# A mixture-of-experts and attention kernel on one core: where the experts' gates are ranked, turned, stored and broadcast, and a loop written out

## The chip, the cores and the metric

One core of one Trainium2 chip. The metric is the device time in microseconds of one launch. The kernel before takes 3795.6 us, the median of three runs (3795.21, 3795.62 and 3795.60).

## What is computed

For x of 4 x 2048 tokens of 256 features, with xn the layer norm of x, the output is x + attention(xn) + experts(xn). The part that the change touches is the experts:

```python
logits = xn @ routing_W.T + expert_bias          # 8 experts
activation = sqrt(softplus(logits))
top_vals, top_idx = top_k(activation, 2)         # the lower index wins a tie
combine = sum(one_hot(top_idx) * top_vals)       # 8 gates a token, 6 of them 0
hdn = silu(xn @ rW1[e] + rb1[e])                 # hidden layer of 128 an expert
routed = sum_e combine[e] * (hdn @ rW2[e] + rb2[e])
shared = silu(xn @ sW1 + sb1) @ sW2 + sb2
```

The attention has 16 heads of 16 features; its scores add a plain dot product and a product of normalised "helical" projections.

## The kernel before

Three stages run one after the other: `tokens` (to about 640 us), `attention` (to about 3714 us) and `project`. Matrix products that must be exact are made of float32 values split into a rounded high part and a low rest, three matmuls a product (`exact`, L347).

**Tokens** works on 16 tiles of 512 tokens: 4 batches (`batch`) of 4 tiles (`j`). Each engine has its own program, and semaphores order them. Batches 0 and 3 are written out; batches 1 and 2 are one hardware loop on every engine (`Fori`, L211, L249, L328, L437, L623). Tile 7 is the last of the loop's first pass. A tile goes like this.

- TensorE (L384 to L434): q projections (`project_qk`), the four value and router projections (into `ps_v`, each of which waits for VectorE to have taken the one two before, L405), k projections, then the second layer of the tile before (`bias` and `second_layer` for the four 128-token blocks `s`, 27 matmuls of 256 columns each and one for the bias), with `turn_gate` ahead of the last block (L419), then the first layer of nine experts (`e`, six matmuls of 512 columns each, into two banks in turn, so that expert e waits for silu e - 2, L426), with the transposes of the next x after e = 4.
- VectorE (L539 to L620): takes values and logits (L478, L480), works out softplus, ends the low parts of the hidden layer of the tile before (`low_hid`), takes the low parts of q (`low_qk`), then waits for GpSimd's root (L580), ranks the eight activations of each token (L583 to L588, five operations), makes the gates (L591), low parts of k, layer-norm sums of the next x (`means`), adds y (`take_y`), splits the turned gates (`split_gate`), normalises the next x, then weighs each expert's hidden values by the broadcast gates (`weigh_hid`, L500). It weighs experts 1 to 3, takes the low part of the next x (`low_xt`, L466), and then weighs one and takes the low part of one in turn (L618).
- GpSimd (L242): the square root of softplus as a power, L243, and the layer norm's 1/sigma.
- ScalarE (L296 to L325): rounded parts of q and k, exp and ln, then a copy of the turned gates (`copy_gate_t`, L281), silu 0 and its rounding (L287, L294), silu 1 to 4, the rounded part of the next x (L257), and the other silus and roundings in turn.
- SyncE (L178 to L208) issues all transfers, in order: x two tiles ahead, q, k and v out to DRAM, the gates out to `GS` (L200), a wait for that store, the gates back in as a broadcast to 128 partitions in two parts of four experts (L203, 1.05 MB each), in batch 0 four stores of the attention weights (L160), then the y of the tile before (L150).

`ps_v` holds the turned gates until `split_gate` has read them; the next tile's projections wait for that (L402, L403). In tile 0 the turn and the copy come later in TensorE's and ScalarE's order (L431, L318), and VectorE splits the second layer's weights between ranking's inputs and ranking (`split_w2`, L578).

**Attention** turns, once for each of 64 heads, a column of maxima with a matmul by the identity (`turn_maxima`, L981), ahead of the weighted sum of values (`weigh`, L932: four matmuls side by side in four column groups).

Of the kernel before, what the change touches and what calls it, by code (L numbers as in the profile page):

```python
# [51 lines left out]
def tokens(nc, a):  # L52

    with ExitStack() as ctx:
        sem = lambda name: ctx.enter_context(nc.semaphore(name))
        sb = lambda name, shape, dt=F32: ctx.enter_context(nc.sbuf_tensor("sb_" + name, shape, dt))
        RING = 6
        GB = B2_ROWS
# [64 lines left out]
        gate_out, gate_in = sem("gate_out"), [sem("gate_in0"), sem("gate_in1")]  # L123
# [7 lines left out]
        LATE_IN = 5 * 16  # L131
        LATE_LOWS = 3
        QK_OUT = 8 * 16
        T = B * TILES

        with nc.Block() as block:

            @block.sync
            def _(sp):
# [35 lines left out]
                sp.dma_start(a["earlier_sb"][:, :], a["earlier"].partition_broadcast(P)).then_inc(late_in, 16)  # L175
                sp.dma_start(low_row[:, :], a["low_row"]).then_inc(hel_in, 16)

                def batch(b, first, last):  # L178
                    for j in range(TILES):
# [31 lines left out]
                with sp.Fori(1, B - 1) as b:  # L211
# [9 lines left out]
            def _(pool):  # L221
# [27 lines left out]
                with pool.Fori(1, B - 1) as b:  # L249
                    batch(b, False)  # L250
# [3 lines left out]
            def _(act):  # L254
# [15 lines left out]
                act.wait_ge(bias_in, 32)  # L270
# [25 lines left out]
                def batch(b, first, last):  # L296
                    for j in range(TILES):
# [16 lines left out]
                        round_hid(t, j, 0)  # L314
                        for e in range(1, 5):
# [12 lines left out]
                with act.Fori(1, B - 1) as b:  # L328
# [4 lines left out]
            def _(pe):  # L333
# [36 lines left out]
                def second_layer(t, s):  # L370
# [13 lines left out]
                def batch(b, first, last):  # L384
                    for j in range(TILES):
# [51 lines left out]
                with pe.Fori(1, B - 1) as b:  # L437
# [7 lines left out]
            def _(dve):  # L445
# [50 lines left out]
                def weigh_hid(t, j, e):  # L496
                    dve.wait_ge(silu_done, t * NX + e + 1)
                    dve.wait_ge(gate_in[(e - 1) // 4], (t + 1) * 16)
# [38 lines left out]
                dve.wait_ge(bias_in, 32)  # L537

                def batch(b, first, last):  # L539
                    for j in range(TILES):  # L540
# [30 lines left out]
                        if not (first and j == 0):  # L571
                            low_hid(t - 1, j - 1, NX - 1)
                        low_qk(t, 0)
# [5 lines left out]

                        dve.wait_ge(active_ready, t + 1)  # L580
                        mine = active[:, :, :].rearrange("p s (e o) -> p s e o", o=1).broadcast_to([P, SUB, NE, NE])
                        other = active[:, :, :].rearrange("p s (o e) -> p s o e", o=1).broadcast_to([P, SUB, NE, NE])
                        dve.tensor_tensor(above[:, :, :, :], other, mine, ALU.is_gt)  # L583
# [796 lines left out]
```

## Time and profile before

| | |
|---|---|
| median of three runs | 3795.6 us |
| the profiled execution | 3792.73 us |
| its span, first to last instruction | 3790.6 us |
| mean granted TensorE clock | 0.989 |
| TensorE busy | 3687.7 us (97%) |
| VectorE busy | 2840.3 us (75%) |
| ScalarE busy | 2590.3 us (68%) |
| GpSimd busy | 115.7 us (3%) |

The profile is of one execution. Times inside it count from the first instruction. PE is TensorE's matmuls, PEld its weight loads, DVE VectorE, ACT ScalarE, POOL GpSimd, SP SyncE; a q behind an engine is its sequencer, which issues transfers. Matmuls are pipelined: the length of one is longer than the distance to the next. A wait is idle time of an engine, put down to what ended it; "issue" is idle time for which the profile shows no cause.

### The profile page before, as it was taken

What the parts mean: (1) busy time and instruction counts of PE and PEld (TensorE: products, weight loads), DVE (VectorE), ACT (ScalarE), POOL (GpSimd) and SP (SyncE); (2) the same over time, 40 slices, a digit from 0 to 9 for tenths busy, and PEclk for the clock granted to TensorE, in tenths of its full rate; (3) what the DMA queues carried; (4) which work ended last, traced back from release to release, by engine and by line L of the source; (5) the groups of instructions that cost most, each with busy time, mean ns of one, the idle gap of its engine ahead of it and who ended that gap; (6) DMA issues with size and microseconds to landing.
All of it is one profiled execution on the core that took longest, in us unless ns stands there. A gap on an engine that the chain in (4) does not pass through costs nothing. (4 is left out here: it accounts for less than half of the span.)

```text
span 3790.6 us, 62221 instructions
## 1 busy us (share of the span) xinstructions
PE 3687.7 (97%) x21474; PEld 2650.2 (70%) x21474; DVE 2840.3 (75%) x3875; ACT 2590.3 (68%) x2796; POOL 115.7 (3%) x62
## 2 busy tenths in 40 slices
PE   7999997899999999999999999999999999999997
PEld 6888886566666666666666666666666666666665
DVE  6766665777777777777777777777777777777753
ACT  4454544677777777777777777777777777777770
POOL 1212120000000000000000000000000000000000
PEclk9999998899999999999999999999999999999999
DMA  7654544655555555555555555555555555555556
GB/s 216 199 159 142 165 142 123 122 112 111 111 111 111 111 111 111 111 111 111 111 111 111 111 111 111 111 111 111 111 111 111 111 111 111 111 111 111 111 125 213
DMA packets 291774, 467.33 MB, mean 123 GB/s; under 512 B 66700, under 2 KB 157354, under 8 KB 281322
## 3 DMA queue, kind: packets, MB, share of 16 engines
q1 hardware_dynamic: 283242, 457.85, 52.4%
q10 hardware_dynamic: 8448, 8.39, 0.7%
q8 instruction: 49, 0.80, 0.1%
q14 instruction: 35, 0.29, 0.0%
HBM read 180.63 MB, written 83.10 MB: 70 GB/s over the span
## 5 line engine op out<-in xcount | busy, mean ns | idle before, releaser
L859 ACT ACTIVATE sb_probs<-ps_attention 128x1024 f32<-128x1024 f32 x2048 | 1970.5, 1028 | 710.4 <-PE ps_attention L920 640.7
L920 PE MATMUL ps_attention<-sb_qa,sb_ka 128*128 128x512 f32 x4096 | 1301.7, 399 | 5.3 <-issue 5.3
L920 PE MATMUL ps_attention<-sb_qb,sb_kb 114*128 114x512 f32 x4096 | 1288.6, 396 | 0.0
L920 PEld LDWEIGHTS ps_attention<-sb_qa,sb_ka 128*128 128x128 f32 x4096 | 766.9, 190 | 280.9 <-issue 112.3
L932 PE MATMUL ps_attention<-sb_probs,sb_v_ones 128*32 128x512 f32 x8192 | 916.2, 593 | 0.0
L920 PEld LDWEIGHTS ps_attention<-sb_qb,sb_kb 114*128 114x128 f32 x4096 | 775.8, 189 | 180.3
L932 PEld LDWEIGHTS ps_attention<-sb_probs,sb_v_ones 128*32 128x32 f32 x8192 | 355.0, 110 | 454.4 <-issue 252.9
L1040 DVE COPY sb_q_own<-ps_attention 128x512 f32<-128x512 f32 x128 | 88.1, 688 | 172.5 <-PE ps_attention L952 172.5
L1147 DVE RECIPROCAL sb_o_sum<-sb_o_sum 128x512 f32<-128x512 f32 x64 | 214.6, 3353 | 2.2
L287 ACT ACTIVATE sb_hid<-ps_tokens,sb_b_sb 128x512 f32<-128x512 f32 x144 | 99.3, 689 | 130.1 <-PE ps_tokens L351 105.1
L351 PE MATMUL ps_tokens<-sb_xt_hi,sb_w_hi 128*128 128x512 f32 x416 | 167.7, 403 | 8.6 <-issue 3.5
L351 PE MATMUL ps_tokens<-sb_xt_lo,sb_w_hi 128*128 128x512 f32 x416 | 165.7, 398 | 0.0
L351 PE MATMUL ps_tokens<-sb_xt_hi,sb_w_lo 128*128 128x512 f32 x416 | 165.7, 398 | 0.0
L380 PE MATMUL ps_tokens<-sb_w_hi,sb_hid_lo 128*128 128x256 f32 x576 | 163.5, 284 | 1.8 <-DVE sb_hid_lo L504 1.8
L376 PE MATMUL ps_tokens<-sb_w_hi,sb_hid_hi 128*128 128x256 f32 x576 | 164.1, 285 | 0.0
L377 PE MATMUL ps_tokens<-sb_w_lo,sb_hid_hi 128*128 128x256 f32 x576 | 163.3, 284 | 0.0
L1112 DVE TENSOR_SCALAR sb_shift_hi<-ps_attention 16x128 fp32r<-16x128 f32 x64 | 17.8, 279 | 183.9 <-PE ps_attention L981 183.9
L1100 DVE TENSOR_REDUCE sb_row_max<-ps_attention 128x4 f32<-128x512 f32 (+1 forms) x192 | 154.5, 861 | 0.0
L1040 DVE COPY sb_q_mate<-ps_attention 128x512 f32<-128x512 f32 x128 | 88.5, 692 | 83.8 <-PE ps_attention L952 83.8
L1134 DVE COPY sb_o_sb<-ps_attention 128x512 f32<-128x512 f32 x64 | 44.3, 692 | 141.5 <-PE ps_attention L932 141.5
L500 DVE TENSOR_TENSOR sb_hid<-sb_hid,sb_gate_b 128x512 f32<-128x512 f32 x128 | 85.1, 687 | 84.0 <-DMA sb_gate_b<-GS 84.0
L952 PE MATMUL ps_attention<-sb_q_src,sb_hel_w 112*128 112x512 f32 x256 | 103.5, 407 | 25.3 <-DMA sb_q_src<-QS 12.5
(160 smaller groups left out, 4248.8 us busy)
## 6 DMA issues: line engine op xcount, KB each, us to landing
sb_ka<-sb_k_high SPq DMA_DIRECT2D x256, 256.0 KB, 4.4
sb_gate_b<-GS SPq DMA_DIRECT2D x32, 1024.0 KB, 6.4
sb_qa<-sb_q_high SPq DMA_DIRECT2D x128, 256.0 KB, 3.8
sb_qb<-sb_q_high SPq DMA_DIRECT2D x128, 256.0 KB, 4.6
sb_qa<-sb_q_low SPq DMA_DIRECT2D x128, 256.0 KB, 5.2
sb_kb<-sb_k_low SPq DMA_DIRECT2D x128, 256.0 KB, 5.4
sb_q_src<-QS SPq DMA_DIRECT2D x128, 128.0 KB, 5.5
sb_k_src<-KS SPq DMA_DIRECT2D x128, 128.0 KB, 2.5
```

Of the source, the lines that this page charges most:

```text
L287: act.activation(hid[:, (j * NX + e) % RING, :], ps_a[:, e % 2, :], ACT.Silu, bias=a["b1_sb"][:, e:e + 1]).then_inc(silu_done, 1)
L351: mm = pe.matmul(out, lhs[l](c), rhs[r](c), start=(k == 0), stop=(k == len(terms) - 1))
L376: pe.matmul(out, hid_hi[:, e, s * P:(s + 1) * P], w2_hi[:, e, :], start=False, stop=False)
L377: pe.matmul(out, hid_hi[:, e, s * P:(s + 1) * P], w2_lo[:, e, :], start=False, stop=False)
L380: mm = pe.matmul(out, hid_lo[:, e, s * P:(s + 1) * P], w2_hi[:, e, :], start=False, stop=(e == NX - 1))
L859: act.activation(probs[:, tb % GROUP, half * HALF:(half + 1) * HALF], ps_s[:, BUF[k], :], ACT.Exp, scale=0.125).then_inc(exp_done, 1)
L920: mm = pe.matmul(ps_s[:, BUF[k], c * 512:(c + 1) * 512], rows[K][s][0:depth, tb * P:(tb + 1) * P], rows[Q][s][0:depth, at:at + 512], start ...
L932: mm = pe.matmul(ps_o[32 * c:32 * c + 32, :], v_ones[:, s, V_SLOT[tb], :], probs[:, tb % GROUP, c * 512:(c + 1) * 512], start=(tb == 0), s ...
L952: pe.matmul(ps_h if out is None else out, hel_w[:, mine, :], src[:, chunk * 512:(chunk + 1) * 512], start=True, stop=True).then_inc(hel_re ...
L1040: dve.tensor_copy(dst[:, :].rearrange("p (q i) -> p q i", q=2)[:, :, chunk * 256:(chunk + 1) * 256], bank.rearrange("p (i q) -> p q i", q= ...
L1100: dve.tensor_reduce(row_max[:, 0, :].rearrange("p (q r) -> p r q", q=2)[:, blk:blk + blks, :], bank.rearrange("p (r q t) -> p r q t", q=2, ...
L1147: dve.reciprocal(o_sum[:, :], o_sum[:, :]).then_inc(o_step, 1)
```

## The change

Ranking goes from the roots to softplus itself (the root keeps the order), right behind softplus, ahead of the low parts of q; the gates are made once the root is there. The gates are turned by `transpose`, inside the third block of the second layer at e = 5. ScalarE copies them, waits for its copy, and issues the store; behind silu 0 and its rounding it waits for the store and issues the broadcast, in three parts of 2, 3 and 3 experts with a semaphore each. VectorE splits the turned gates behind both additions to y. The 256 bytes for ranking are loaded ahead of the second part of the weights. The loop is written out on all engines. The attention's `turn_maxima` uses `transpose` too.

```diff
+        SPREAD = ((0, 2), (2, 5), (5, NE))
-        LATE_IN = 5 * 16
+        LATE_IN = 4 * 16
+        BIAS_IN = 3 * 16
+        TURN_AT = 5
...
                         sp.dma_start(a["bvr_sb"][:, :], a["bvr"].partition_broadcast(P)).then_inc(bias_in, 16)
+                        sp.dma_start(a["earlier_sb"][:, :], a["earlier"].partition_broadcast(P)).then_inc(bias_in, 16)
...
-                        sp.wait_ge(gate_t_out, t + 1)
-                        if first and j == 0:
-                            sp.wait_ge(w_lo_ready, 3)
-                        sp.dma_start(a["GS"], gate_t[:, :]).then_inc(gate_out, 16)
-                        sp.wait_ge(gate_out, (t + 1) * 16)
-                        for k in range(2):
-                            sp.dma_start(gate_b[:, k * 4:(k + 1) * 4, :],
-                                         a["GS"][k * 4:(k + 1) * 4, :].rearrange("(o e) t -> o e t", o=1).broadcast_to([P, 4, TOK])).then_inc(gate_in[k], 16)
-                with sp.Fori(1, B - 1) as b:
+                for b in range(1, B - 1):
...
                     act.activation(gate_t[:, :], ps_v[0:NE, 0, :], ACT.Copy).then_inc(gate_t_out, 1)
+                    act.wait_ge(gate_t_out, t + 1)
+                    act.dma_start(a["GS"], gate_t[:, :]).then_inc(gate_out, 16)
+
+                def spread_gates(t):
+                    act.wait_ge(gate_out, (t + 1) * 16)
+                    for k, (lo, hi) in enumerate(SPREAD):
+                        act.dma_start(gate_b[:, lo:hi, :],
+                                      a["GS"][lo:hi, :].rearrange("(o e) t -> o e t", o=1).broadcast_to([P, hi - lo, TOK])).then_inc(gate_in[k], 16)
...
                         silu(t, j, 0)
                         round_hid(t, j, 0)
+                        if not (first and j == 0):
+                            spread_gates(t)
                         for e in range(1, 5):
                             silu(t, j, e)
                         if first and j == 0:
                             copy_gate_t(t)
                         if not (last and j == TILES - 1):
                             round_xt(t + 1, j + 1)
+                        if first and j == 0:
+                            act.wait_ge(w_lo_ready, 3)
+                            spread_gates(t)
...
-                        mm = pe.matmul(ps_v[:, 0, s * P:(s + 1) * P], gate[:, s, :], a["ident_sb"][:, :], start=True, stop=True)
+                        mm = pe.transpose(ps_v[:, 0, s * P:(s + 1) * P], gate[:, s, :], a["ident_sb"][:, :])
...
                     for e in range(NX):
+                        if turned is not None and e == TURN_AT:
+                            turn_gate(turned)
...
                                 bias(t - 1, s)
-                                if s == SUB - 1:
-                                    turn_gate(t)
-                                second_layer(t - 1, s)
+                                second_layer(t - 1, s, t if s == SUB - 2 else None)
...
+                        dve.wait_ge(soft_ready, t + 1)
+                        mine = softplus[:, :, :].rearrange("p s (e o) -> p s e o", o=1).broadcast_to([P, SUB, NE, NE])
+                        other = softplus[:, :, :].rearrange("p s (o e) -> p s o e", o=1).broadcast_to([P, SUB, NE, NE])
+                        dve.tensor_tensor(above[:, :, :, :], other, mine, ALU.is_gt)
...
                         low_qk(t, 0)
                         low_qk(t, 1)
...
+                        dve.wait_ge(rank_ready, t + 1)
                         dve.wait_ge(active_ready, t + 1)
...
                             take_y(t - 1, (j - 1) % 4, 0)
-                            split_gate(t, j)
...
                             normalise(t + 1, j + 1, (j + 1) % 4)
-                        if first and j == 0:
-                            split_gate(t, j)
-                        else:
+                        if not (first and j == 0):
                             take_y(t - 1, (j - 1) % 4, 1)
+                        split_gate(t, j)
...
-                    pe.matmul(ps_h[0:TB, 0:P], best[:, :], a["ident_sb"][:, :], start=True, stop=True).then_inc(shift_ready, 1)
+                    pe.transpose(ps_h[0:TB, 0:P], best[:, :], a["ident_sb"][:, :]).then_inc(shift_ready, 1)
```

## Rows read from the trace of the kernel before

**Rows 1.** The page, its first line.
```profile
span 3790.6 us, 62221 instructions
```

**Rows 2.** Windows: length, busy us of PE, PEld, DVE, ACT, POOL; PEclk, DMA share, GB/s.
```profile
356.10:393.30 37.20, 36.34 (x231) 32.73 (x230) 24.96 (x63) 18.22 (x28) 7.01 (x3) 1.00 0.51 153
244.40:247.80 3.40, 3.40 (x15) 3.21 (x14) 1.33 (x7) 1.84 (x3) 0.00 (x0) 0.51 0.31 69
319.40:322.80 3.40, 3.40 (x11) 2.74 (x10) 0.38 (x1) 1.33 (x3) 0.00 (x0) 0.51 0.08 14
306.00:309.00 3.00, 3.00 (x19) 2.56 (x18) 0.00 (x0) 1.61 (x3) 0.00 (x0) 1.00 0.92 371
1000.00:2000.00 1000.00, 1000.00 (x5788) 683.82 (x5787) 791.71 (x931) 757.31 (x774) 0.00 (x0) 1.00 0.53 112
```

**Rows 3.** Waits of TensorE, 60 to 616 us: total, times, longest.
```profile
PE ps_tokens L351 <- DVE sb_logit L480: 11.9, 13, 2.1
PE ps_tokens L351 <- issue: 3.5, 1, 3.5
```

**Rows 4.** Timeline of tile 7: start, length, engine, line, operation [idle before].
```profile
287.78 5.81 POOL L243 TENSOR_TENSOR sb_active<-sb_softplus,sb_powers 128x32 f32<-128x32 f32 x1 [24.48 <-DVE sb_softplus L570]
...
293.62 0.43 DVE L583 TENSOR_TENSOR sb_above<-sb_active 128x256 f32<-128x256 f32 x1 [4.00 <-POOL sb_active L243]
...
295.79 0.40 DVE L591 SCALAR_TENSOR_TENSOR sb_gate<-sb_rank,sb_active 128x32 f32<-128x32 f32 x3
...
297.01 1.06 PE L358 MATMUL ps_tokens<-sb_ident,sb_gate 128*128 128x128 f32 x8
...
297.82 0.36 PE L376 MATMUL ps_tokens<-sb_w_hi,sb_hid_hi 128*128 128x256 f32 x1
...
298.19 0.59 ACT L281 ACTIVATE sb_gate_t<-ps_tokens 8x512 f32<-8x512 f32 x1 [9.19 <-PE ps_tokens L358]
...
300.31 1.22 SPq L200 DMA_DIRECT2D GS<-sb_gate_t  x1
...
303.51 0.63 ACT L294 ACTIVATE sb_hid_hi<-sb_hid 128x512 fp32r<-128x512 f32 x1
...
304.18 0.69 ACT L287 ACTIVATE sb_hid<-ps_tokens,sb_b_sb 128x512 f32<-128x512 f32 x1
...
305.28 0.39 PE L351 MATMUL ps_tokens<-sb_xt_hi,sb_w_hi 128*128 128x512 f32 x1
...
305.35 0.81 SPq L203 DMA_DIRECT2D sb_gate_b<-GS  x2
...
309.13 1.03 ACT L257 ACTIVATE sb_xt_hi<-ps_tokens 128x1024 fp32r<-128x1024 f32 x1
...
309.56 1.90 DVE L500 TENSOR_TENSOR sb_hid<-sb_hid,sb_gate_b 128x512 f32<-128x512 f32 x3 [4.68 <-DMA sb_gate_b<-GS]
...
311.37 1.22 DVE L466 TENSOR_TENSOR sb_xt_lo<-ps_tokens,sb_xt_hi 128x1024 fp32r<-128x1024 f32 x1
```

**Rows 5.** Instructions by line: duration in ns, least, median and most.
```profile
L341 PE MATMUL ps_tokens<-sb_ident,sb_xn x128: 271/273/476, 10.1 to 574.9; 128*128 128x128 f32 x128
...
L243 POOL TENSOR_TENSOR sb_active<-sb_softplus,sb_powers x16: 5431/5811/5812, 25.4 to 590.8; 128x32 f32<-128x32 f32 x16
...
L203 SPq DMA_DIRECT2D sb_gate_b<-GS x32: 325/383/437, 42.6 to 608.7; - x32
...
L1269 ACTq DMA_DIRECT2D out<-sb_out_sb x16: 378/379/429, 3727.7 to 3787.1; - x16
```

**Rows 6.** Timeline of TensorE in attention, 2001.9 to 2002.4 us.
```profile
2002.02 0.28 PE L981 MATMUL ps_attention<-sb_ident,sb_best 128*16 128x128 f32 x1
2002.14 0.27 PE L981 MATMUL ps_attention<-sb_ident,sb_best 128*16 128x128 f32 x1
2002.25 0.59 PE L932 MATMUL ps_attention<-sb_probs,sb_v_ones 128*32 128x512 f32 x1
```

**Rows 7.** Waits of TensorE, 0 to 60 us.
```profile
PE ps_tokens L341 <- DVE sb_xn L460: 14.9, 2, 10.1
```

More of the change, by code:

```diff
@@ L122, in tokens @@
         qk_out = sem("qk_out")
-        gate_out, gate_in = sem("gate_out"), [sem("gate_in0"), sem("gate_in1")]
+        gate_out, gate_in = sem("gate_out"), [sem(f"gate_in{k}") for k in range(len(SPREAD))]
         v_out, y_out = sem("v_out"), sem("y_out")
@@ L174, in _ @@
                 sp.dma_start(a["low_gate"][:, :], a["low_b2"]).then_inc(late_in, 16)
-                sp.dma_start(a["earlier_sb"][:, :], a["earlier"].partition_broadcast(P)).then_inc(late_in, 16)
                 sp.dma_start(low_row[:, :], a["low_row"]).then_inc(hel_in, 16)
@@ L248, in _ @@
                 batch(0, False)
-                with pool.Fori(1, B - 1) as b:
+                for b in range(1, B - 1):
                     batch(b, False)
@@ L269, in _ @@
                 round_w(1)
-                act.wait_ge(bias_in, 32)
+                act.wait_ge(bias_in, BIAS_IN)
                 def round_qk(t, m):
@@ L327, in _ @@
                 batch(0, True, False)
-                with act.Fori(1, B - 1) as b:
+                for b in range(1, B - 1):
                     batch(b, False, False)
@@ L368, in bias, with second_layer @@
                               start=True, stop=False)
-                def second_layer(t, s):
+                def second_layer(t, s, turned=None):
                     out = ps_y[:, s // 2, (s % 2) * E:(s % 2 + 1) * E]
                     for e in range(NX):
+                        if turned is not None and e == TURN_AT:
+                            turn_gate(turned)
                         if s == 0:
@@ L436, in _ @@
                 batch(0, True, False)
-                with pe.Fori(1, B - 1) as b:
+                for b in range(1, B - 1):
                     batch(b, False, False)
@@ L497, in weigh_hid @@
                     dve.wait_ge(silu_done, t * NX + e + 1)
-                    dve.wait_ge(gate_in[(e - 1) // 4], (t + 1) * 16)
+                    dve.wait_ge(gate_in[next(k for k, (lo, hi) in enumerate(SPREAD) if e - 1 < hi)], (t + 1) * 16)
                     slot = hid[:, (j * NX + e) % RING, :]
@@ L536, in _ @@
                 low_w(1)
-                dve.wait_ge(bias_in, 32)
+                dve.wait_ge(bias_in, BIAS_IN)
                 def batch(b, first, last):
@@ L572, in batch @@
                             low_hid(t - 1, j - 1, NX - 1)
+                        dve.wait_ge(soft_ready, t + 1)
+                        mine = softplus[:, :, :].rearrange("p s (e o) -> p s e o", o=1).broadcast_to([P, SUB, NE, NE])
+                        other = softplus[:, :, :].rearrange("p s (o e) -> p s o e", o=1).broadcast_to([P, SUB, NE, NE])
+                        dve.tensor_tensor(above[:, :, :, :], other, mine, ALU.is_gt)
+                        step(dve.tensor_tensor(level[:, :, :, :], other, mine, ALU.is_equal))
+                        earlier = a["earlier_sb"][:, :].rearrange("p (o e f) -> p o e f", o=1, e=NE).broadcast_to([P, SUB, NE, NE])
+                        step(dve.tensor_tensor(level[:, :, :, :], level[:, :, :, :], earlier, ALU.mult))
+                        step(dve.tensor_tensor(above[:, :, :, :], above[:, :, :, :], level[:, :, :, :], ALU.add))
+                        dve.tensor_reduce(rank[:, :, :], above[:, :, :, :], AX.X, ALU.add).then_inc(rank_ready, 1)
                         low_qk(t, 0)
@@ L578, in batch @@
                             split_w2()
+                        dve.wait_ge(rank_ready, t + 1)
                         dve.wait_ge(active_ready, t + 1)
-                        mine = active[:, :, :].rearrange("p s (e o) -> p s e o", o=1).broadcast_to([P, SUB, NE, NE])
-                        other = active[:, :, :].rearrange("p s (o e) -> p s o e", o=1).broadcast_to([P, SUB, NE, NE])
-                        dve.tensor_tensor(above[:, :, :, :], other, mine, ALU.is_gt)
-                        step(dve.tensor_tensor(level[:, :, :, :], other, mine, ALU.is_equal))
-                        earlier = a["earlier_sb"][:, :].rearrange("p (o e f) -> p o e f", o=1, e=NE).broadcast_to([P, SUB, NE, NE])
-                        step(dve.tensor_tensor(level[:, :, :, :], level[:, :, :, :], earlier, ALU.mult))
-                        step(dve.tensor_tensor(above[:, :, :, :], above[:, :, :, :], level[:, :, :, :], ALU.add))
-                        dve.tensor_reduce(rank[:, :, :], above[:, :, :, :], AX.X, ALU.add).then_inc(rank_ready, 1)
-                        dve.wait_ge(rank_ready, t + 1)
                         for r in range(3):
@@ L622, in _ @@
                 batch(0, True, False)
-                with dve.Fori(1, B - 1) as b:
+                for b in range(1, B - 1):
                     batch(b, False, False)
```

## The prediction

> **What bounds the kernel now.** I read the head of the page first: the profiled execution spans 3790.6 us [rows 1]. Then a table by windows: one tile of the tokens stage (356.1 to 393.3 us) keeps TensorE busy for 36.34 of 37.20 us, and in the attention stage (1000 to 2000 us) it is busy the whole time at full clock [rows 2]. So TensorE sets the end in both stages, and only what it executes or waits for counts. Its waits come next: from tile 1's end to the last tile it waits 13 times, 11.9 us in all, for VectorE's additions of the value and router projections (L480), at most 2.1 us at a time, and once for 3.5 us "issue", for nothing that the profile shows [rows 3]. Twice the granted clock falls to 0.51 for 3.4 us, in the windows from 244.4 and from 319.4 us [rows 2]; each costs 1.7 us. Ahead of the second TensorE had just stood still for the 3.5 us, ahead of the first for the longest of the 13 waits.
>
> The 13 waits have one root, to be seen in the timeline of tile 7 (277.7 to 318.2 us) [rows 4]. GpSimd takes the root in 5.81 us, VectorE stands still 4.00 us for it, ranks, and ends the gates at 296.19. TensorE turns them at 297.01, ScalarE copies them, SyncE stores them at 300.31 and broadcasts them at 305.35, 5.0 us later. VectorE waits 4.68 us for the first half, weighs three experts from 309.56 and takes the low part of the next x only at 311.37, though ScalarE's high part of it was ready at 310.16. From there it works without a pause, ends late, and TensorE waits in the next tile.
>
> **Turning by `transpose`.** The old call runs two matmuls for each block (x8 for four blocks, 297.01 to 297.82: 0.81 us) [rows 4]. The new one is the form that L341 uses for x, which the trace shows once a call (8 records for 8 blocks, 128 in the stage [rows 5]). Four records fewer at 0.10 us: 0.40 us of TensorE's own time in 15 tiles, **-6.0 us**; in tile 0 a wait swallows it. In attention, one of two records goes for each head: the second starts at 2002.14, the weighted sum of the first column group behind it at 2002.25 [rows 6]. Bounds: nothing (if the other three column groups of the sum, which the code issues beside it, hide it) and the whole 0.23 us from 2002.02 to 2002.25. I take the one record's 0.11, as the held group finishes last: 63 heads, **-6.9 us**.
>
> **The written-out loop.** One back edge goes, with its 3.5 us of stillness and the slow clock behind it: **-5.2 us** (bounds: 3.5 and 5.2). Entering and leaving the loop cost TensorE no wait in rows 3, so nothing is added there; the extra batch of instructions is fetched along the way.
>
> **Ranks beside the root.** Five VectorE operations move from behind L243 to beside it. Between 293.62 and 295.79 they took 2.17 us; VectorE has 4.00 us free there [rows 4], so they are hidden, with 1.8 us left. The gates come 2.2 us earlier relative to the root, at about 294.0 in tile 7. If ranking took over 4.0 us, the gates would be late next. What moves behind it: the low parts of q and k; in tile 0 they come 2.2 us later and hold the first layer, but TensorE then waits 4.8 us for xn anyway (14.9 less 10.1) [rows 7], which depends on VectorE work that ends when it did. Zero, between -0.5 and +2.
>
> A row and a rule stand against each other here. The root's duration hardly moves over the 16 tiles, median 5811 and most 5812 ns, least 5431 [rows 5], with VectorE's low parts beside it each time. I take no change. By the Trainium skill, GPSIMD Engine Reference, Specifications, GpSimd shares its SBUF interfaces with VectorE instructions that have two SBUF inputs, as several of the ranking operations have; by that the root would grow, and the sum would be nearer to that of rival 4.
>
> **Turn, copy, store.** The turn moves 12 matmuls and one bias forward (13 steps of 0.12 us): to about 295.4, 1.4 us behind the gates, so TensorE waits for nothing. ScalarE copies at 296.2 (its copy came 1.2 us after the turn's start, 0.4 less now), then waits for its own copy and issues the store. Nothing else is queued on it until silu 0, which ends right ahead of the rounding at 303.51 [rows 4]. SyncE's issue of this store took 1.22 us behind the stores of K; even so the store is in flight by 298, and by SyncE's 5.0 us from issue to broadcast it has landed by 302.
>
> **Broadcast.** Now three, behind silu 0 and its rounding. Ahead of the next silu ScalarE's sequencer has three issues. SyncE's took 325 to 437 ns, ScalarE's in the last stage 378 to 429 ns [rows 5]: 1.2 us. I let them start as the rounding starts (303.51), since issuing is the sequencer's; silu 1 then starts at 304.75 in place of 304.18 and ends at 305.45, while TensorE wants its bank at 305.28 [rows 4]. So 0.27 us in 15 tiles, **+4.0 us**. Bounds: 0, if the issues are no hindrance, and 0.9 us a tile (+13.5), if they wait for the rounding's end at 304.14.
>
> With TensorE 0.4 us earlier, the broadcast is issued at 303.2 where it would be at 304.95. The first old half, 1.05 MB, took 4.2 us; at the 371 GB/s of 306 to 309 us [rows 2] that is 2.8 us of moving and 1.4 us of lead. The new pieces are 0.52, 0.79 and 0.79 MB: they land at 306.0, 308.1 and 310.2. VectorE weighs expert 3 from the second piece, so by 309 it is ready for the low x, whose high part comes at 309.76. It starts then and not at 310.97: 1.2 us gained, and I take 0.9, since SyncE's store of y and load of x, no longer queued behind the broadcast, now run beside it. In batch 0 the stores of the attention weights (four a tile) do so too; there, in three of the 13 waits, I take no gain. The other ten held 9.2 us of the 11.9; the long ones keep about 1.2. **-8.0 us**, and with the 2.1 us wait goes the slow clock at 244.4: **-1.7 us**. The last second layer walks behind the same chain: **-0.9 us**. The gate split of VectorE now stands behind the last addition to y; its readers, the next tile's projections and biases, come 20 us later: nothing. The 256-byte load for ranking moves ahead of the second weights load: nothing, as ScalarE waits for that larger load anyway. The queues passed: SyncE's y and x go some 4 us sooner, GpSimd's queue issues none.
>
> **Sum.** -6.0 - 6.9 - 5.2 + 4.0 - 8.0 - 1.7 - 0.9 = -24.7 us. The profiled execution took 3792.7 us, 2.1 around its span; the sum gives 3768.0. The median of the runs is 2.9 us higher, so 3770.9 us. A difference under 0.2% (7.6 us) counts as none.
>
> **Rivals.** (1) The waits stay: something other than the gates paces VectorE, such as the high x. Then -8.0 falls away: 3779 us. For it: only 1.2 us lies between the high and the low part of x in rows 4. Against: in that tile the gates, not x, ended the 4.68 us. Chance 0.14. (2) The attention record was hidden beside the other column groups: 3778 us, 0.11. (3) The broadcast shares the transfer engines evenly with y and x: 1.05 MB of theirs go between, so the second piece lands 2.8 us later, at 310.9, expert 3 starts 0.5 us later than before, and 11 waits grow by that, four in batch 0 by 1.3 us: -24.7 + 8.0 + 5.5 + 5.2, 3790 us, no difference. Against: a queue of small packets (1 KB) beside one of large ones. Chance 0.10. Beside it the Trainium skill, DMA: Bandwidth & Descriptors, Issuing engines are not separate DMA queues, says that transfers from several issuers interleave on the same 16 engines and that spreading them saves only issue time; by it this rival gains weight. (4) The root is held while ranking runs, 2.2 us; the gates come 0.8 us behind the turn, with 0.3 us more for the handover, 1.1 us: 15 tiles, +16.5, 3787 us, 0.04. (5) **Slower:** ScalarE's issues cost what SyncE's store of the gates cost, 1.22 us each. Silu 1 starts at 307.2, TensorE stands still 2.8 us in 15 tiles (+42), and with a slow clock behind each (+25): -28.7 + 67, 3834 us. It turns the whole to a loss from 1.9 us of stall a tile, that is 0.9 us an issue. For it: one issue on a crowded queue. Against: the rows of both engines for large transfers, all under 0.44 us. Chance 0.06. That `transpose` still runs twice is excluded by L341's count.
>
> **Numbers.** My forecast has 0.55. Best bounds: 3.9 us of waits, 4.0 of issues and some of the attention record more give 3760; rivals 1 and 2 together give 3786, and rival 4 3787. Range 3760 to 3787. Faster by over 0.2% (below 3788.0): 0.55 + 0.14 + 0.11 and parts of 3 and 4, 0.83; same 0.09; slower 0.08.
>
> **What would show it.** Turn x4 at half the time; no "issue" wait near 318; L480 waits under 4 us in all; first weighing some 2.7 us sooner behind silu 0; silu 1 held by about 0.6 us. The prediction is wrong if TensorE waits for silu 1 by over 1 us, if expert 3 still waits past 310, or if the attention stage is no shorter.

## The result, and the profile after

The changed kernel takes **3830.0 us** (median of 4 runs, 3823.4 to 3832.8) against 3795.4 us before, a ratio of 1.0092 (95% interval 1.0080 to 1.0104): slower by 34.6 us. The forecast was 3770.9 us with a range of 3760 to 3787. What came is the fifth rival, to which the prediction gave 0.06. The profiled execution took 3829.9 us.

First the page's first line (before: [rows 1]).

```profile
span 3828.0 us, 61302 instructions
```

The waits of TensorE come next, of the whole tokens stage, 0 to 677.4 us (engine and line, awaited engine, tile and line: total, times, longest). They answer to [rows 3], which start at 60 us.

```profile
PE ps_tokens L359 <- ACT sb_hid L290: 47.2, 17, 3.5
PE ps_tokens L349 <- DVE sb_xn L468: 12.2, 2, 10.1
PE ps_tokens L359 <- DVE sb_qk_lo L478: 4.2, 1, 4.2
PE ps_tokens L359 <- DVE sb_xt_lo L474: 2.7, 2, 2.4
PE ps_tokens L359 <- DVE sb_logit L488: 2.1, 2, 1.3
PE ps_tokens L390 <- DVE sb_hid_lo L512: 0.8, 2, 0.6
```

The wait for nothing ("issue") is gone, and the waits for VectorE's router addition (L488, L480 before) have shrunk to 2.1 us. In their place stands one that was hardly there: 47.2 us in 17 waits for ScalarE's silu. Before, over the same stage (0 to 636 us), it was this:

```profile
PE ps_tokens L351 <- ACT sb_hid L287: 0.7, 1, 0.7
```

Windows of one slow-clock stretch and of 37 us, 337 to 374 us (columns as in [rows 2]):

```profile
330.70:334.10 3.40, 3.40 (x11) 2.51 (x10) 1.29 (x2) 0.69 (x1) 0.00 (x0) 0.50 0.94 355
...
337.00:374.00 37.00, 33.70 (x208) 30.10 (x207) 24.57 (x62) 15.70 (x26) 7.02 (x3) 0.97 0.44 122
```

The granted clock is at 0.50, the lower of its two levels (1.2 GHz), in thirteen stretches of 3.4 us and one of 10.2 us of the tokens stage; before there were three of 3.4 and one of 6.8. The one at 330.7 us begins 1.1 us after a stillness of 2.69 us. In the 37 us TensorE is busy for 33.70 of 37.00 us, where it was 36.34 of 37.20 [rows 2].

Tile 7 (300.00 to 340.44 us) shows how it comes about. ScalarE from the timeline (start, length, engine, line, operation, [idle before]; ACTq is its sequencer issuing transfers):

```profile
324.11 0.69 ACT L290 ACTIVATE sb_hid<-ps_tokens,sb_b_sb 128x512 f32<-128x512 f32 x1 [5.60 <-PE ps_tokens L359]
324.83 0.63 ACT L297 ACTIVATE sb_hid_hi<-sb_hid 128x512 fp32r<-128x512 f32 x1
324.83 3.88 ACTq L283 DMA_DIRECT2D sb_gate_b<-GS  x3
328.82 1.27 ACT L290 ACTIVATE sb_hid<-ps_tokens,sb_b_sb 128x512 f32<-128x512 f32 x2 [3.36 <-issue]
```

The three issues stand where the prediction put them, beside the rounding, but last **3.88 us** and not 1.2. Silu 1 starts at 328.82, 0.11 us behind their end, with 3.36 us idle ahead of it. TensorE needs the bank that silu 1 frees, as the timeline of its matmuls shows:

```profile
326.46 0.40 PE L359 MATMUL ps_tokens<-sb_xt_lo,sb_w_hi 128*128 128x512 f32 x1
329.56 0.50 PE L359 MATMUL ps_tokens<-sb_xt_hi,sb_w_hi 128*128 128x512 f32 x1 [2.69 <-ACT sb_hid L290]
```

The issues of all 16 tiles by line (duration in ns: least, median, most; then first and last start):

```profile
L283 ACTq DMA_DIRECT2D sb_gate_b<-GS x48: 345/1434/2871, 44.6 to 648.1; - x48
```

In every later tile the first of the three takes 345 ns; the long ones are the second and the third (in tile 7: 345, 1563 and 1905 ns).

SyncE's queue in the same tile (timeline):

```profile
322.66 1.28 SPq L194 DMA_DIRECT2D KS<-sb_qk_lo  x1
323.98 1.26 SPq L153 DMA_DIRECT2D PART<-sb_y  x1
325.29 1.93 SPq L149 DMA_DIRECT2D sb_x<-x  x1
```

The issue of K's last store ends 0.9 us ahead of the broadcast, and the store of y and the load of x go out beside it. The latter two now take 1.26 and 1.93 us to issue, where they took 0.68 and 0.70 us.

**The sum.** Tokens stage: its last matmul ends at 677.4 us against 635.3 us, +42.1. Worked out of the waits and the clock: all waits of TensorE together 69.2 us against 39.1 us, +30.1; slow clock 54.4 us against 17.0 us, half of which is lost, +18.7; 64 matmuls fewer at 0.10 us, -6.4. That is +42.4, an estimate that accounts for the whole. In tiles 1 to 15 the waits for silu 1 alone are 42.0 us, and a slow clock stands behind twelve of them. The rest of the span, attention above all, is 4.7 us shorter. Tiles 0 and 1 take 42.1 and 42.3 us, where they took 36.4 and 38.1 us. (A tile is counted from its first q matmul to the next tile's.)

### The profile page after: what moved, and what is told of

It is laid out like the page before. It is cut to its first block and busy times, and to the rows that moved or that the text cites. A ratio compares the mean times of both kernels' runs of the same rounds, so it can differ in the third digit from the quotient of the medians.

```text
span 3828.0 us, 61302 instructions
## 1 busy us (share of the span) xinstructions
PE 3695.9 (97%) x21346; PEld 2556.6 (67%) x21346; DVE 2847.7 (74%) x3875; ACT 2586.5 (68%) x2796; POOL 116.6 (3%) x62
## 5 line engine op out<-in xcount | busy, mean ns | idle before, releaser
L938 PE MATMUL ps_attention<-sb_probs,sb_v_ones 128*32 128x512 f32 x8192 | 905.5, 594 | 0.0
L938 PEld LDWEIGHTS ps_attention<-sb_probs,sb_v_ones 128*32 128x32 f32 x8192 | 253.4, 110 | 567.1 <-issue 519.6
L359 PE MATMUL ps_tokens<-sb_xt_hi,sb_w_hi 128*128 128x512 f32 x416 | 177.2, 426 | 54.0 <-ACT sb_hid L290 47.2
L359 PE MATMUL ps_tokens<-sb_xt_lo,sb_w_hi 128*128 128x512 f32 x416 | 173.7, 417 | 0.0
L359 PE MATMUL ps_tokens<-sb_xt_hi,sb_w_lo 128*128 128x512 f32 x416 | 173.4, 417 | 0.0
L1118 DVE TENSOR_SCALAR sb_shift_hi<-ps_attention 16x128 fp32r<-16x128 f32 x64 | 17.8, 279 | 171.0 <-PE ps_attention L987 171.0
L359 PEld LDWEIGHTS ps_tokens<-sb_xt_hi,sb_w_hi 128*128 128x128 f32 x416 | 83.8, 202 | 80.3 <-ACT sb_hid L290 54.9
```

Source lines behind the costliest of these rows:

```text
L359: mm = pe.matmul(out, lhs[l](c), rhs[r](c), start=(k == 0), stop=(k == len(terms) - 1))
L938: mm = pe.matmul(ps_o[32 * c:32 * c + 32, :], v_ones[:, s, V_SLOT[tb], :], probs[:, tb % GROUP, c * 512:(c + 1) * 512], start=(tb == 0), s ...
```

## The experiments

All kernels but e4, e7, e13, e14 and e15 start from the changed kernel. Ratios are to the kernel before, run on the same chip, with a 95% interval behind.

**Who issues, and what is in flight beside it.** Two causes can act here, and both can be true. One is the place: ScalarE's issues bar silu 1. The other is the load: issues are long because of what other transfers do at that time, whichever engine issues. (The theories A, B and C in the expectations divide the second: SyncE issuing at the same moment, transfers in flight, or a queue's second transfer waiting for its own first.)

e1: SyncE issues the three pieces, behind K's stores and ahead of y.

```diff
+ sp.wait_ge(gate_out, (t + 1) * 16)
+ if first and j == 0:
+     sp.wait_ge(w_lo_ready, 3)
+ for k, (lo, hi) in enumerate(SPREAD):
+     sp.dma_start(gate_b[:, lo:hi, :],
+                  a["GS"][lo:hi, :].rearrange("(o e) t -> o e t", o=1).broadcast_to([P, hi - lo, TOK])).then_inc(gate_in[k], 16)
...
  store_y(t - 1)
...
- spread_gates(t)
```

> The changed kernel, but SyncE issues the three broadcasts (ahead of its store of y) and ScalarE only the store of the gates. If ScalarE's stall behind its own issues is the whole loss (its three issues hold silu 1 back by 3.4 us, TensorE stands 2.7 us and runs slow for 3.4 us), TensorE's waits for silu 1 (43.7 us) and the slow stretches in tiles 2 to 15 go and the time is 3765 to 3775 us. Rival: the gates' way through the transfer engines, now beside nothing, was a second loss: then 3760. Second rival: the loss was elsewhere (ranking, turning early): it stays near 3830.

e2: ScalarE issues, but SyncE holds its store of y and its load of x (and in batch 0 the stores of the attention weights, which stand ahead of y) until the third piece has landed. e3: it holds them only until silu 1 is done.

```diff
+ sp.wait_ge(gate_in[len(SPREAD) - 1], (t + 1) * 16)      # e2
+ sp.wait_ge(silu_done, t * NX + 2)                       # e3
...
  store_y(t - 1)
```

> The changed kernel, but SyncE holds its store of y and load of x until the broadcasts have landed. Theory A (ScalarE's second and third issue are slow, 1.4 and 2.1 us, because SyncE issues at the same moment): both fall to 0.35 us, silu 1 is held by 0.6 us, 3770 us. Theory B (they are slow because SyncE's transfers are in flight): the same fall, as y and x are not in flight either. Theory C (a queue's second and third broadcast wait for its own first): the issues stay 1.4 and 2.1 us and the time near 3830 us.

> The changed kernel, but SyncE holds its store of y and load of x only until silu 1 is done, so it issues them right behind ScalarE's three issues. Theory A: ScalarE's issues fall to 0.35 us each, the pieces land later than in the run that holds SyncE until landing, since y and x then share the engines. Theory B: the issues are a little faster than in the changed kernel. Theory C: they stay 1.4 and 2.1 us, 3830 us.

Measured: e1 3782.2 us, 0.9972 (0.9959 to 0.9984); e2 3779.6 us, 0.9966 (0.9953 to 0.9978); e3 3785.4 us, 0.9980 (0.9970 to 0.9990). SyncE's queue in tile 7 of e1, and ScalarE in tile 7 of e2 (timelines):

```profile
303.31 2.88 SPq L204 DMA_DIRECT2D sb_gate_b<-GS  x3
```

```profile
301.59 2.05 ACTq L284 DMA_DIRECT2D sb_gate_b<-GS  x3
303.74 1.26 ACT L291 ACTIVATE sb_hid<-ps_tokens,sb_b_sb 128x512 f32<-128x512 f32 x2 [1.53 <-PE ps_tokens L360]
```

Both causes act. Slow issues are not ScalarE's own: SyncE pays 1.22, 1.14 and 0.43 us for the same three right behind K's stores, but bars no silu. And without y and x beside them ScalarE's three take 2.05 us in place of 3.88, TensorE's waits for silu shrink to 13.1 us, and from tile 2 to the end of the stage no slow clock follows; e3 has the same short issues (2.01 us), and of the 7.2 us by which its profile is longer than e2's, tile 0 alone makes 4.6. In e2 the second issue still takes 1.19 us although SyncE issues nothing beside it; of SyncE's transfers only those issued before, K's stores last, can still be under way. That made them the next suspect.

**K's stores.** e11: as the changed kernel, with K's stores held until silu 1 is done; y and x, which stand behind K on SyncE's queue, then come later too. e8: this and the hold of e2, run once; e12 is the same kernel, run four times.

```diff
  for m in range(4):
+     if m == 2:
+         sp.wait_ge(silu_done, t * NX + 2)     # e8, e11, e12
...
+ sp.wait_ge(gate_in[len(SPREAD) - 1], (t + 1) * 16)     # e8, e12
...
  store_y(t - 1)
```

> A look at the price of an issue: the changed kernel with y and x held as before and SyncE's stores of K held too, until silu 1 is done, so that nothing is in flight while ScalarE issues. If transfers in flight make an issue slow, the three take 0.35, 0.43 and 0.45 us, as in tile 0 with y and x held, and silu 1 is held by 0.6 us instead of 2.1. Rival: the second issue of a queue always waits for the first (1.1 us as with y and x alone held). The time says little, since K's stores now meet the broadcasts.

> The changed kernel with only K's stores held until silu 1 is done; y and x follow them on SyncE's queue without a further wait. Nothing is in flight at ScalarE's issues: 0.35, 0.44 and 0.45 us, TensorE stands still 0.1 us a tile. If y and x only hurt through the issues, 3767 us. Rival: K, y and x share the engines with the broadcasts and the pieces land 1 to 2 us later; VectorE's chain ends late: 3770 to 3778.

> The same kernel as the look with K, y and x held, now timed: 3767 us, 0.7% below the kernel before. Theory: with ScalarE's issues cheap, the prediction's other terms hold: no waits for the projections, 36.3 us a tile. Rival: the one time was lucky by 5 us or more.

Measured: e8 3766.8 us (one run); e11 **3771.6 us**, 0.9939 (0.9924 to 0.9955); e12 **3766.8 us**, 0.9926 (0.9911 to 0.9941). e12 in tile 7, the timeline of ScalarE, of TensorE behind silu 1 and of SyncE, and then its waits of TensorE in the tokens stage, from 60 us on:

```profile
297.28 1.30 ACTq L286 DMA_DIRECT2D sb_gate_b<-GS  x3
298.69 1.34 ACT L293 ACTIVATE sb_hid<-ps_tokens,sb_b_sb 128x512 f32<-128x512 f32 x2 [0.78 <-DVE sb_hid_lo L515]
```

```profile
298.91 0.40 PE L362 MATMUL ps_tokens<-sb_xt_lo,sb_w_hi 128*128 128x512 f32 x1
299.43 0.50 PE L362 MATMUL ps_tokens<-sb_xt_hi,sb_w_hi 128*128 128x512 f32 x1
299.76 0.39 PE L362 MATMUL ps_tokens<-sb_xt_hi,sb_w_lo 128*128 128x512 f32 x1
```

```profile
301.42 2.50 SPq L196 DMA_DIRECT2D KS<-sb_qk_lo  x1
```

```profile
PE ps_tokens L393 <- DVE sb_hid_lo L515: 0.8, 2, 0.6
PE ps_tokens L362 <- ACT sb_hid L293: 0.6, 2, 0.3
```

With neither K nor y and x beside them the three issues take 345, 438 and 453 ns, the prices that the prediction took; a queue's second transfer doesn't wait for its own first. A tile takes 36.30 us. Silu 1 is still a little late: the two matmuls behind it start 0.52 and 0.33 us after the ones ahead of them, where 0.23 us is usual, some 0.4 us a tile. e11, one wait away from the changed kernel, is 58 us faster than it.

Shown: the loss came from issues drawn out by SyncE's transfers. Three issues take 3.88 us with all of these, 2.05 us without y and x, and 1.30 us without K as well, so taken away in this order y and x are the larger part (1.83 us and 50 us of the kernel) and K the smaller (0.75 us and 13 us). No run has y and x beside the issues without K, so in another order the shares may differ. e11 delays K, y and x alike, so its gain can't be put down to K alone. Its tokens stage is 3.5 us longer than e12's, and 3.4 us of that are tile 0 (41.2 us against 37.8). Not shown is what in the chip holds an issue. In e12 it is now K's fourth store whose issue takes 2.50 us, with three stores of K and ScalarE's broadcast under way.

**Spacing the issues.** e5: one issue behind the first rounding, one behind silu 1, one behind silu 2, so that none stands ahead of silu 1 but the short one. e6: this and the hold of e2.

```diff
- spread_gates(t)
+ spread_gates(t, [0])
  for e in range(1, 5):
      silu(t, j, e)
+     if not (first and j == 0) and e < len(SPREAD):
+         spread_gates(t, [e])
```

> The changed kernel with its three issues taken apart: one behind silu 0 and its rounding, one behind silu 1, one behind silu 2. Theory: an issue costs 0.35 us on an idle system and 1 to 2 us while other transfers are in flight or being issued; ScalarE has 0.7 us free behind each silu. So the first costs nothing, the other two hold silu 2 and 3 by about 1 us each beyond what is free: TensorE stands still some 1 to 1.5 us a tile instead of 2.8, and no slow clock follows: 3780 us. Rival: the cost comes only of three issues in a row on one queue; then spaced ones cost 0.35 each: 3767.

> The changed kernel with the issues taken apart as before, and with SyncE's store of y and load of x held until the broadcasts have landed. Held alone gave 3779.6 us with silu 1 late by 2.1 us and TensorE standing 0.85 us in 14 tiles. With the first issue (0.35) alone ahead of silu 1 and the second (1.1) ahead of silu 2, whose slack is 0.7, the stall should fall to 0 to 0.3 us a tile: 3767 to 3771 us. Rival: the pieces land later by some 1 us each and VectorE's chain ends late again: 3775 or more.

Measured: e5 3831.8 us, 1.0099 (1.0082 to 1.0116); e6 3776.8 us, 0.9955 (0.9938 to 0.9972). e5's timeline of ScalarE in its tile 7, SyncE's last issue there, and its waits of TensorE, 60 to 640 us:

```profile
326.26 0.34 ACTq L284 DMA_DIRECT2D sb_gate_b<-GS  x1
...
326.94 1.15 ACTq L284 DMA_DIRECT2D sb_gate_b<-GS  x1
...
328.33 1.81 ACTq L284 DMA_DIRECT2D sb_gate_b<-GS  x1
```

```profile
326.71 1.97 SPq L149 DMA_DIRECT2D sb_x<-x  x1
```

```profile
PE ps_tokens L362 <- DVE sb_logit L491: 26.7, 15, 1.9
PE ps_tokens L362 <- DVE sb_xt_lo L477: 15.0, 13, 2.4
PE ps_tokens L362 <- ACT sb_hid L291: 1.7, 3, 1.1
```

Silu 1 is on time, and the kernel is no faster than the changed one. The second piece lands as late as there (10.7 us behind silu 0's start, 10.2 there), and VectorE has no stall of TensorE in which to make that good: TensorE waits 41.7 us for VectorE in the place of silu. So the pieces' late landing is a loss of its own, as large as the barred silu's: the two stand beside each other, and taking away one leaves the other. SyncE's last issue ends at 328.68, and ScalarE's third runs on for 1.46 us with no other issue beside it: two engines issuing at the same moment is not what draws it out, while transfers in flight remain. In e6, without y and x beside them, waits of 11.8 us for VectorE are left, and most of the loss is gone.

**The rest of the change.** e4: the kernel before with its loops written out. e14: only TensorE's. e15: all but TensorE's. e7: e4 with both turns by `transpose`.

```diff
- with pe.Fori(1, B - 1) as b:      # e4, e7, e14; the other four engines' in e4, e7, e15
+ for b in range(1, B - 1):
...
- mm = pe.matmul(ps_v[:, 0, s * P:(s + 1) * P], gate[:, s, :], a["ident_sb"][:, :], start=True, stop=True)
+ mm = pe.transpose(ps_v[:, 0, s * P:(s + 1) * P], gate[:, s, :], a["ident_sb"][:, :])     # e7, and attention's
```

> The kernel before with the loop written out and nothing else. The prediction's term: TensorE's 3.5 us of stillness near 318 us and the slow clock behind it go, -5.2 us (bounds 3.5 and 5.2): 3790 us. Rival: the engines' other back edges or the fetching of the longer program cost or give back something: between 3792 and 3796.

> The kernel before with only TensorE's loop written out. If TensorE's back edge is the whole gain of the written-out loop (-11.5 us in that run), the time is 3782 to 3784. If it is the prediction's term alone, 3.5 us of stillness and 1.7 of slow clock, it is -5.2 us, 3788 to 3790, and the rest comes from the other engines' loops.

> The kernel before with every engine's loop written out but TensorE's. If the other engines' loop work (register arithmetic ahead of waits and issues, the broadcast's late second half in two tiles) is what the prediction left out, the time falls by some 6 us while TensorE's 3.5 us stay: 3787 to 3789. If TensorE's back edge is all, it stays at 3793 to 3795.

> The kernel before with the loop written out and both transposes, and nothing of the gates' new way. The loop alone gave -11.5 us. The two transposes by the prediction: -6.0 (0.40 us in 15 tiles) and, as the attention stage of the changed kernel shows, -4.5 (0.072 us for each of 63 heads): 3771 us. Rival: the 0.4 us a tile is given back as longer waits for VectorE, whose chain is paced by the gates' landing and not by TensorE: then 3777.

Measured: e4 3781.6 us, 0.9973 (0.9961 to 0.9984); e14 3789.2 us, 0.9988 (0.9979 to 0.9998); e15 3793.8 us, 0.9993 (0.9984 to 1.0003); e7 3779.4 us, 0.9964 (0.9950 to 0.9978). Waits of TensorE for L480 and "issue", 60 to 640 us, in e4, e14, e15 and e7:

```profile
PE ps_tokens L351 <- DVE sb_logit L480: 8.7, 12, 1.6
```

```profile
PE ps_tokens L351 <- DVE sb_logit L480: 13.3, 12, 2.6
```

```profile
PE ps_tokens L351 <- DVE sb_logit L480: 13.6, 13, 2.0
PE ps_tokens L351 <- issue: 3.8, 1, 3.8
```

```profile
PE ps_tokens L351 <- DVE sb_logit L480: 17.1, 13, 3.0
```

TensorE's loop alone is worth 4.9 us by the medians, the others' 0.3 us, which is none, and all together 11.5 us. The intervals are wide enough (6 to 15 us for e4, 1 to 8 us for e14) that the surplus over the two parts may be noise. In e4's profile both slow clocks of 244 and 319 us are gone as well as the wait; e14 keeps a wait of 2.6 us near 320 and a slow clock behind it. Why the waits for L480 come out shorter in e4's profile stays open. In e7 the tokens stage keeps nothing of the 6 us that the turn should give: the waits for VectorE grow by 8.4 us. The attention stage and all behind it take 3150.3 us, against e4's 3154.7.

e10: e12 with the ranking back behind the root and the turn back at its old place. e9: e12 with only tile 0's ranking moved back.

```diff
- second_layer(t - 1, s, t if s == SUB - 2 else None)     # e10
+ if s == SUB - 1:
+     turn_gate(t)
+ second_layer(t - 1, s)
...
+ dve.wait_ge(active_ready, t + 1)      # e10, ahead of the ranking and behind the low parts
...
+ if not (first and j == 0):            # e9, where the changed kernel ranks
+     ranks()
...
+ if first and j == 0:                  # e9, behind split_w2
+     ranks()
```

> The changed kernel with K, y and x held, but ranking again waits for GpSimd's root, and the gates are turned ahead of the last block as before. The gates come 2.1 us later and the turn 1.5 us later, but the broadcast is issued behind silu 0 all the same. Theory: the store of the gates, from an idle queue, still lands before silu 0 is rounded, so ranking beside the root earns nothing: 3767 us. Rival: the later gates hold the turn (TensorE stands still about 0.8 us a tile) or the store lands after the rounding and holds silu 1: 3775 to 3785.

> The changed kernel with K, y and x held (3766.8 us, one time), and in tile 0 alone ranking goes back behind the split of the second layer's weights, so that the low parts of q and k are not late there. In the changed kernel tile 0 waits 4.2 us for them and runs slow at 30.3 us. If that delay is the cause of tile 0's longer time (38.9 us against 36.5 in the kernel before), tile 0 falls to about 36.5 and the time to 3764 us. Rival: tile 0 is set by the next x's normalisation and nothing changes: 3767.

Measured: e10 3766.2 us, 0.9925 (0.9910 to 0.9941); e9 3764.8 us, 0.9920 (0.9906 to 0.9933). Neither differs from e12. In e10 the gates are stored later (20.1 us into the tile against 18.5) and the broadcast goes out at the same 24.83 us, as it stands behind silu 0. Ranking beside the root and turning early earn nothing here. e9's tile 0 is 0.8 us shorter, but its stage ends no earlier (614.4 against 613.9 us), as its tile 9 is 1.1 us longer, which has nothing to do with tile 0; in time the gain is too small to tell.

**Order in place of another engine.** e13: the kernel before, with loops and turns as in e7; SyncE stores the gates and broadcasts them in the two old halves ahead of K's stores.

```diff
  for m in range(4):
+     if m == 2:
+         sp.wait_ge(gate_t_out, t + 1)
+         if first and j == 0:
+             sp.wait_ge(w_lo_ready, 3)
+         sp.dma_start(a["GS"], gate_t[:, :]).then_inc(gate_out, 16)
+         sp.wait_ge(gate_out, (t + 1) * 16)
+         for k in range(2):
+             sp.dma_start(gate_b[:, k * 4:(k + 1) * 4, :],
+                          a["GS"][k * 4:(k + 1) * 4, :].rearrange("(o e) t -> o e t", o=1).broadcast_to([P, 4, TOK])).then_inc(gate_in[k], 16)
```

> The kernel before with the loop written out and both transposes (3779.4 us), and on SyncE's queue the store of the gates and the two broadcasts moved ahead of K's stores. Ranking, turn and ScalarE stay as before. Theory: what held the gates was K's stores in flight, not the engine that issues: the store lands some 2.5 us after its issue, the broadcast goes out near 23 us into the tile, ahead of the changed kernel's 24.8, with cheap issues, and VectorE's chain never ends late: 36.2 us a tile, 3765 to 3768 us. Rival: SyncE standing for the gates holds K's stores back, ScalarE's first rounding of the next tile waits for them, and the time is 3775 or more.

Measured: **3755.0 us**, 0.9892 (0.9875 to 0.9908), the fastest of all: 39 us under the kernel before, 75 us under the changed one. SyncE's queue in tile 7 (timeline), that tile's window, and all waits of TensorE, 60 to 603 us, follow:

```profile
286.11 0.29 SPq L191 DMA_DIRECT2D GS<-sb_gate_t  x1
287.58 0.80 SPq L194 DMA_DIRECT2D sb_gate_b<-GS  x2
...
290.84 2.75 SPq L200 DMA_DIRECT2D KS<-sb_qk_lo  x1
```

```profile
266.02:301.91 35.89, 35.89 (x228) 32.32 (x226) 26.09 (x63) 18.05 (x29) 7.03 (x3) 1.00 0.54 162
```

```profile
PE ps_tokens L381 <- DVE sb_hid_lo L505: 0.8, 2, 0.6
```

From store to first broadcast it is 1.47 us here, and was 5.04 us behind K [rows 4]. The ranking and the turn stand where they stood before. TensorE is busy without a break. From e7 this kernel differs only in SyncE's order, and it is 24 us faster by the medians (0.9892 against 0.9964). A tile is 0.41 us shorter than e12's, which is what the late silu 1 costs there: even cheap issues on ScalarE are not free. The rest of the distance to e12 lies in tiles 0 and 1 (72.1 us against 76.3).

## Why the prediction was wrong

**The step that failed is the price of ScalarE's issues**: "+4.0", with bounds of 0 and 13.5. What it measured is a stall of TensorE of 2.4 to 3.5 us in each of tiles 1 to 15, 42.0 us in all, and a slow clock behind twelve of them, 20.4 us at 1.7 us each: 62.4 us. The path was right (issues beside the rounding, silu 1 behind them, TensorE behind silu 1); the duration of an issue was not. The first of the prediction's own signs of being wrong, a wait for silu 1 of over 1 us, came in all fifteen tiles. The prediction took 325 to 437 ns an issue from large transfers that had a quiet queue, and let the 1.22 us store behind K stand for a rival of 0.06. The trace of before held stronger evidence, which no row of the prediction shows: SyncE's timeline in tile 7 of the kernel before.

```profile
292.98 4.25 SPq L191 DMA_DIRECT2D KS<-sb_qk_hi  x1
...
299.05 1.21 SPq L191 DMA_DIRECT2D KS<-sb_qk_lo  x1
```

One issue there takes 4.25 us, the last 1.21. On such a queue the bound for three issues was several us, not 1.2, and 0.9 us an issue, the break-even of rival 5, was inside the range. In the old order SyncE waited 5 us for the gates' own store ahead of the broadcast, with no transfer issued in between, and paid 0.33 to 0.44 us an issue; in e1, where it comes straight from K's stores, it paid 1.22 and 1.14 us for the first two.

With the issues as cheap as supposed, the same step costs 0.4 us a tile (e12's tile less e13's), a little over the 0.27 us that the prediction worked out.

The other steps:
- **Rival 5** named the mechanism, its stall (2.8 us; 2.69 in tile 7, 42.0 in all against its 42), the slow clock behind it, and the total (3834; 3830). Its split was off: not 1.22 us each, but 0.35, then 1.0 to 1.7, then 1.4 to 2.9. That the total comes so near is in part luck: the slow clock cost 4.6 us less than its 25, and the rest of the change gave 3.7 us less than its 28.7 (by the spans, +37.4 less 62.4).
- **Landings**: the pieces were to land 2.8, 4.9 and 7.0 us behind the first issue. In tile 7 they landed at 6.8, 9.5 and 12.0, in e12's at 4.2, 6.5 and 8.4. Even in e12 the first piece of 0.52 MB takes the 4.2 us that the half of 1.05 MB took; at the prediction's 371 GB/s that is an estimate of 2.8 us of lead and not 1.4, though here two more pieces follow within 1 us. The first weighing came 7.6 us behind silu 0's start and not sooner than before (6.8).
- **Rival 3** is borne out in part: y and x beside the broadcast delay it. In tile 7 the third piece lands 8.0 us behind its own issue with y and x held (e2), 8.8 us with y and x issued 0.8 us behind the broadcast (e3), and 10.0 us with them beside it (the changed kernel). The Trainium skill, DMA: Bandwidth & Descriptors, Issuing engines are not separate DMA queues, says that the transfers of all engines interleave, and that spreading issues over engines only saves the sequencer's time, usually small beside the transfer. With the first the trace agrees, by these three numbers. The second misleads in this kernel: the third issue takes 1.91 of the 10.0 us to its landing, and all three, 3.88 us, stand in front of a silu that TensorE waits for. The measurement decides.
- **Waits for L480**, -8.0, and the slow clock at 244, -1.7: the waits are gone as forecast. In the changed kernel that proves nothing, as silu 1's stall gives VectorE its time; in e5, which lacks the stall, they are 26.7 us. With the issues quiet (e11, e12) they are gone without a stall, so rival 1 is refuted.
- **Loop**, -5.2: 4.9 measured alone (e14). With all loops out, 11.5, whose surplus may be noise. The Trainium skill, Runtime: NRT & Kernel Launch, Instruction fetch mechanics, says that a taken branch out of the window of prefetched instructions stalls the engine; the 3.5 us of [rows 3] that vanish with TensorE's loop agree.
- **Turn**, -6.0: the turn is x4 and a tile's own work 0.4 us shorter, but e7 gives it back to the waits for VectorE; only with VectorE on time (e12, e13) is it kept.
- **Attention**, -6.9: 4.7 us. Not hidden, so rival 2 is refuted as put (e7 against e4: 4.4 us), but a head gains 0.07 us and not 0.11.
- **Ranks beside the root**: hidden, as forecast; the gates come right behind the root and 1.4 us ahead of the turn. By e10 it is worth nothing.
- **Tile 0**: "zero, between -0.5 and +2" measured +5.7 us, and tile 1 another +4.2, of which 2.5 are its wait for silu 1. With SyncE's later transfers held until the pieces have landed (e12) it is +1.4 and +0.5: that is inside the range, and the rest comes from transfers beside the pieces. Whether the ranking has a share in the 1.4 stays open: e9's and e10's tile 0, with the old ranking, are 0.8 and 1.1 us shorter, but e14's differs from that of before by 1.1 us though its edit doesn't touch it.
- **Rival 4** is refuted. GpSimd's root of tile 7 and VectorE's ranking, from the timeline, and the root by line in all tiles:

```profile
309.61 5.81 POOL L238 TENSOR_TENSOR sb_active<-sb_softplus,sb_powers 128x32 f32<-128x32 f32 x1 [29.66 <-DVE sb_softplus L578]
...
310.05 0.47 DVE L584 TENSOR_TENSOR sb_above<-sb_softplus 128x256 f32<-128x256 f32 x1
```

```profile
L238 POOL TENSOR_TENSOR sb_active<-sb_softplus,sb_powers x16: 5808/5810/6298, 25.9 to 631.1; 128x32 f32<-128x32 f32 x16
```

The root's median is 5810 ns with all the ranking beside it and was 5811 without [rows 5]. The growth that the prediction sets against its row did not come.

The chance of 0.83 for a gain rested on that one price. With the issues as quiet as supposed, e11 takes 3771.6 us beside the forecast 3770.9, but this closeness is in part luck. In its profile tiles 0 and 1 take 5.5 us longer than before, where the prediction had nothing, and the rest of the tokens stage is 23.3 us shorter, where its terms add up to 17.8: two errors cancel.

## What to carry to other kernels

Price a transfer's issue from rows of the stretch in which it will stand, on every queue that is busy there, and take the longest row as the bound: what is in flight can make an issue several times as long. Moving a critical transfer to another engine's queue did not take it past the bulk transfers here, and put the wait in front of that engine's compute. Issue it ahead of the bulk (e13), or hold the bulk (e12). A step that is made earlier earns only what the next one in its queue lets through.

## What the runs showed of the hardware

- An issue of the same 0.5 to 0.8 MB broadcast takes 0.33 to 0.45 us with no bulk transfer beside it (e12). Right behind four stores of 256 KB it took 1.2 to 1.4 us for the first and 0.8 to 1.2 for the second from SyncE (e1, tiles 1 to 15), and 0.9 to 1.2 us for the second from ScalarE (e2). With a store and a load of 0.5 MB issued beside it as well, ScalarE's second took 1.0 to 1.7 us and its third 1.4 to 2.9 (changed kernel). ScalarE's first stayed at 0.35 us throughout.
- ScalarE's next instruction of compute behind an issue starts when the issue ends (0.11 us later, tile 7 of the changed kernel), though the one ahead of it runs beside it.
- Issues can be long with no other engine issuing: in e13, where SyncE issues everything, K's fourth store in a row took 2.75 us and the store of y behind it 2.31 us.
